# A gated recurrence with a mixture of experts: GpSimd's scatters are made to wait for steps of the recurrence

## The chip, the cores and the metric

One core of a Trainium2 chip. The metric is the device time of one execution in microseconds (us). Times of the kernel before: a median of 704.75 us over three runs (699.62 to 705.55).

## The reference

Input x is 32 sequences of 256 tokens with 128 values each. Everything is float32. First a recurrent block with a gate, then a mixture of eight experts of which each token takes two, and a shared expert; each block ends in a normalization.

```
xn = layernorm(x) * ln_w + ln_b
u  = xn @ Ws.T + bs + xn @ Wi.T + bi            # 16 values per token
h  = tanh(h @ A.T + u[t])                       # 256 steps, one after the other, 32 sequences at once
x1 = layernorm(x + (h_all @ Wo.T + bo) * sigmoid(xn @ Wg.T + bg) + x)

scores = softmax(x1 @ gate_w.T)                 # 8 experts
idx    = top_k(scores + gate_b, 2);  w = scores[idx]
expert(x) = silu((x @ w1 + b1) * (x @ w3 + b3)) @ w2 + b2      # 128 -> 176 -> 128
out = layernorm(x1 + sum over both experts of w * expert(x1) + shared_expert(x1))
```

## The kernel before

The 256 steps are cut into 16 tiles of 16 steps (512 tokens each). All five engines run through the same program counter n, a "slot": slot n from 0 to 255 holds step n of the recurrence, and everything else is put into slots by tables (AT, ROUTE, SLOT). An engine works through its own list in order; what stands in slot n on one engine isn't tied to slot n on another but by semaphores.

A step is one matmul on TensorE (L1263, into the PSUM tile pu) and one tanh on ScalarE (L637, into hT). Each tanh adds 1 to the semaphore h_ready, so h_ready is n when the steps 0 to n−1 are done; TensorE waits on it at L1262. Beside the steps the engines do the rest of each tile: statistics and normalization of the input (rstd_in, a power, is made by GpSimd at L539), the gate, the output projection, the second normalization into x1 (L1079 on VectorE), the router (VectorE, L824 to L920), and the shared expert.

Tokens of two tiles make a routing group: (0,1), (2,3), ..., (14,15). When a group is routed, GpSimd scatters its rows of x1 into the DRAM buffer xs, in which the tokens of an expert lie together. A row has 130 floats: the values, where its result goes (written by an iota at L575), and its weight. A group needs 2 tiles x 4 x 2 = 16 scatters of 128 rows each, one indirect DMA each (scatter_in, L541 to L553). The first scatter of a group waits for the group's weights (gain_ready), for the iotas and for the second copy of the rows; the others of the group wait for nothing, so GpSimd issues them as fast as its own list lets it. Which slot a scatter stands in is said by scatters(n) at L216: scatter i of a group stands in slot first + int(i / rate), where first is 16 times the group's later tile plus the table's "scatter" (77 for tiles up to 9, 71 for tile 11, 52 for 13, 34 for 15), and rate is RATE of the later tile, or 0.5 where RATE has none (tiles 1, 3, 5, 7).

From slot 250 on pages are worked on: 256 tokens of one expert each. Pages 0 to 32 come from tiles 0 to 9, the others from all the rest. SyncE loads a page from xs (L461) and the expert's weights (L466); the first page waits until all scatters of tiles 0 to 9 have landed (L454). TensorE transposes a page (L1345), then follow three matmuls, the gating on VectorE and ScalarE, two matmuls down, and GpSimd scatters the results into ys (scatter_out, L558). At the very end ys is summed with the shared expert's result and normalized.

What of the code is touched: RATE (L67) and the loop over slots in the GpSimd block (L576, L577).

Of the kernel before, what the change touches and what calls it, by code (L numbers as in the profile page):

```python
# [6 lines left out]
def rnn_gate_moe_block(nc, x, Ws, bs, Wi, bi, Wo, bo, Wg, bg, ln_w, ln_b, A,  # L7
# [4 lines left out]
    B, S, D = x.shape  # L12
    N = A.shape[0]
    E, _, H = w1.shape
    P = 128
    STEPS = 16
    TOK = B * STEPS
    Q = TOK // P
    TILES = S // STEPS
# [44 lines left out]
        13: dict(top=44, tanh=45, exp=46, score=46, best=47, take=47, choose=48, rank=49, place=50, weigh=50, count=50, table=50, sums=50, passed=50, pages=50, scatter=52),  # L64
        15: dict(top=28, tanh=28, exp=29, score=29, best=30, take=30, choose=31, rank=32, place=32, weigh=33, count=33, table=33, sums=33, passed=33, pages=33, scatter=34)}

    RATE = {9: 1, 11: 2, 13: 2, 15: 2}  # L67

    PAD_AT, PAGES_FROM = 276, 250
    LOOK = 4  # L70
# [15 lines left out]
    def routed(what, b):  # L86
        k = GROUPS[b][-1]
        return STEPS * k + ROUTE_LATE.get(k, ROUTE)[what]

    def event(what, n, after=0):  # L90
        found = [k for k in range(TILES) if at(what, k) == n - after]
        return found[0] if found else None
# [5 lines left out]
    def group_of(k):  # L98
        return next(b for b, tiles in enumerate(GROUPS) if k in tiles)
# [91 lines left out]
    def pages_at(what, n):  # L191
        return [(u, UNITS[u][2]) for u in stage(what, n) if UNITS[u][1] == "page"]

    def page_start(j):
        return UNITS[UNIT_OF_PAGE[j]][0]
# [3 lines left out]
    for j in range(sum(PAGES)):  # L199
        n = page_start(j) - LOOK  # L200
        if j >= NW:
            n = max(n, SLOT[UNIT_OF_PAGE[j - NW]]["down_too"])
        if j >= NX:
            n = max(n, SLOT[UNIT_OF_PAGE[j - NX]]["send"])
# [6 lines left out]
    def summed(n, after):  # L211
        return SUM_SLOT.get(n - after)
# [3 lines left out]
    def scatters(n):  # L216
        found = []
        for b, tiles in enumerate(GROUPS):
            first = routed("scatter", b)
            rate = RATE.get(tiles[-1], 0.5)  # L220
            if n >= first:
                found += [(b, i) for i in range(2 * Q * len(tiles)) if n == first + int(i / rate)]
        return found
# [4 lines left out]
    with ExitStack() as ctx:  # L228
# [6 lines left out]
        def sem(name):  # L235
            return ctx.enter_context(nc.semaphore(name))
# [113 lines left out]
        h_ps, h_ready, ho_ps, og_ready, ogT_ps = sem("h_ps"), sem("h_ready"), sem("ho_ps"), sem("og_ready"), sem("ogT_ps")  # L350
# [21 lines left out]
        def wait(eng, s, v):  # L372
            if v > 0:
                eng.wait_ge(s, v)
# [19 lines left out]
        def scattered(b):  # L394
            return 16 * 2 * Q * len(GROUPS[b])
# [10 lines left out]
        def _(sp):  # L406
# [62 lines left out]
            for n in range(BEGIN, END):  # L469
# [12 lines left out]
                for _, j, c in [load for load in loads if load[0] == n]:  # L482
                    load_page(j, c)
# [24 lines left out]
        @block.gpsimd  # L508
        def _(g):
            g.memset(ident[:, :], 0.0).then_inc(pool_step, 1)  # L510
            g.wait_ge(pool_step, 1)
            g.affine_select(out=ident[:, :], in_=ident[:, :], compare_op=ALU.not_equal, fill=1.0,
                            base=0, pattern=[[-1, P]], channel_multiplier=1).then_inc(id_made, 1)
            g.memset(neghalf[:, :], -0.5).then_inc(const_made, 1)

            g.wait_ge(const_made, 1)

            def constants():
                g.memset(bz[:, :, E:2 * E], FILLER)
                g.memset(best[:, :, 2:8], FILLER)  # L520
                g.memset(pad[:, :, 0:D], 0.0).then_inc(pad_made, 1)
                g.memset(pad[:, :, GAIN:ROW], 0.0).then_inc(pad_made, 1)
                g.iota(pad[:, :, DEST].bitcast(int32), pattern=[[1, HALF]], base=SLOTS_OUT, channel_multiplier=HALF).then_inc(pad_made, 1)
                g.iota(region_i[:, :], pattern=[[STRIDE // P, E]], base=0, channel_multiplier=0)
                g.iota(at_i[:, :], pattern=[[PAGE, max(PAGES)]], base=0, channel_multiplier=0)
                g.iota(start_i[:, :], pattern=[[1, E]], base=0, channel_multiplier=0)
                g.memset(lower[:, :, :], 1.0)
                g.memset(tri_f[:, :], 1.0).then_inc(pool_step, 1)
                g.wait_ge(pool_step, 2)
                g.affine_select(out=lower[:, :, :], in_=lower[:, :, :], compare_op=ALU.is_ge, fill=0.0,  # L530
                                base=0, pattern=[[1, E], [-1, E]], channel_multiplier=0)
                g.affine_select(out=tri_f[:, :], in_=tri_f[:, :], compare_op=ALU.is_ge, fill=0.0,
                                base=-1, pattern=[[1, P]], channel_multiplier=-1).then_inc(consts_set, 1)

            def rsqrt(w, turn):
                i = turn % NORMS[w]
                g.wait_ge(ve_ready[w], turn + 1)
                wait(g, normed[w], turn - NORMS[w] + 1)
                g.tensor_tensor(out=rstd[w][i][:, :], in0=ve[w][i][:, :], in1=neghalf[:, :], op=ALU.pow).then_inc(pool_r[w], 1)  # L539

            def scatter_in(b, i):  # L541
                t, rest = divmod(i, 2 * Q)
                c, q = divmod(rest, Q)
                k = GROUPS[b][t]
                if i == 0:
                    g.wait_ge(gain_ready, b + 1)
                    g.wait_ge(dest_made, GROUPS[b][-1] + 1)
                    for tile in GROUPS[b]:
                        g.wait_ge(second_copied[tile % NE], 16 * (tile // NE + 1))
                r = (k % NE) * 2 * Q + c * Q + q  # L550
                g.indirect_dma_start(out=xs[:, :],  # L551
                                     out_offset=bass.IndirectOffsetOnAxis(ap=place_i[b % NB][:, c, t * Q + q:t * Q + q + 1], axis=0),
                                     in_=x1[:, r, :], in_offset=None).then_inc(xs_scattered[b], 16)  # L553

            def scatter_out(j):
                g.wait_ge(evacuated, UNIT_OF_PAGE[j] + 1)
                for h in range(HALF):
                    g.indirect_dma_start(out=ys[:, :],  # L558
                                         out_offset=bass.IndirectOffsetOnAxis(ap=xp[j % NX][:, h, DEST:DEST + 1].bitcast(int32), axis=0),
                                         in_=yp[j % NY][:, h, :], in_offset=None,  # L560
                                         bounds_check=SLOTS_OUT - 1, oob_is_err=False).then_inc(y_scattered[j % NY], 16)

            for n in range(BEGIN, END):
                k = event("in_rstd", n)
                if k is not None:
                    rsqrt("in", k)
                if n == -12:
                    constants()
                k = event("second", n)
                if k is not None:  # L570
                    if k >= NE:
                        g.wait_ge(xs_scattered[group_of(k - NE)], scattered(group_of(k - NE)))
                    first = (k % NE) * 2 * Q
                    dest = x1[:, first:first + 2 * Q, DEST].bitcast(int32).rearrange("p (c q) -> p c q", c=2)
                    g.iota(dest, pattern=[[1, 2], [2, Q]], base=2 * TOK * k, channel_multiplier=2 * Q).then_inc(dest_made, 1)  # L575
                for b, i in scatters(n):  # L576
                    scatter_in(b, i)  # L577
                for u, j in pages_at("send", n):
                    scatter_out(j)
                k = summed(n, 4)  # L580
                if k is not None:
                    rsqrt("out", k)
# [797 lines left out]
```

## Time and profile before

| | us |
|---|---|
| median of three runs | 704.75 |
| lowest, highest | 699.62, 705.55 |
| the profiled execution | 702.56 |
| its span, first to last instruction | 700.5 |

The profile is of one execution, the one of 702.56 us. "Busy" is the time in which an engine executed something; PE is TensorE, ACT ScalarE, DVE VectorE, POOL GpSimd and SP SyncE. PEclk is the granted clock of TensorE as a share of 2.4 GHz; 0.50 is its other level, 1.2 GHz. In a row of the timeline the brackets at the end hold the idle time of the engine ahead of the instruction and what ended it: a line of another engine, "issue" where nothing shown was waited for, "remote" where the one that released it isn't known.

### The profile page before, as it was taken

How to read it: one execution, taken by the hardware profiler on the slowest of the kernel's cores; microseconds unless marked ns; L12 is line 12 of the kernel's file. 1: busy time of each engine (PE TensorE's matmuls, PEld its weight loads, DVE VectorE, ACT ScalarE, POOL GpSimd, SP SyncE). 2: the span in 40 equal slices, each digit the busy share in tenths (PEclk: the TensorE clock that was granted, in tenths of full speed). 3: DMA queues.
4: the chain of work that ended last, by engine and by line, in shares of the span. 5: the costliest groups of instructions: out<-in, count | busy, mean ns of one | idle time of the engine just before them, and what ended most of it. 6: DMA issues, size and time to landing. Idle time of an engine off the chain costs nothing.

```text
span 700.5 us, 11221 instructions
## 1 busy us (share of the span) xinstructions
PE 546.0 (78%) x2878; PEld 432.2 (62%) x2878; DVE 339.5 (48%) x1503; ACT 338.7 (48%) x870; POOL 303.1 (43%) x337
## 2 busy tenths in 40 slices
PE   5899998979798684738864865668989888888883
PEld 4567775767586563627753755556878776666541
DVE  6345874756546382506541373223444443344784
ACT  4557763646355351214532451335666655554465
POOL 3100034453627244352355436444555555556242
PEclk9979995968667685557976797679999999999997
DMA  2841122212212111336323333434555556540693
GB/s 82 193 156 40 41 78 67 68 49 63 75 50 64 43 50 35 107 106 180 106 83 100 108 110 122 145 85 139 156 163 154 157 165 171 168 132 23 219 353 149
DMA packets 58228, 79.81 MB, mean 114 GB/s; under 512 B 11182, under 2 KB 37803, under 8 KB 58166
## 3 DMA queue, kind: packets, MB, share of 16 engines
q1 hardware_dynamic: 48940, 61.64, 30.4%
q0 software_dynamic: 8640, 16.93, 7.0%
q8 instruction: 24, 0.39, 0.2%
q10 hardware_dynamic: 586, 0.53, 0.2%
q14 instruction: 38, 0.31, 0.2%
HBM read 47.85 MB, written 25.84 MB: 105 GB/s over the span
## 4 chain that ended last, share of the span: by engine, by line
PE 48%; another core or an unknown queue 16%; DVE 12%; issue 11%; ACT 7%; DMA 2%; SPq 1%; DVEq 1%; ACTq 1%; POOL 0%; POOLq 0%
PE pu L1263 10%; PE py L1208 5%; PE p L1191 5%; PE ph L1201 4%; PE py L1209 4%; PE p L1196 4%; PE pm L1322 2%; DVE z L1002 2%; ACT hT L637 2%; PE pt L1345 2%; DVE z L1007 1%; ACT t3a L616 1%; DMA weights<-ys 1%; DVE yp L1028 1%
## 5 line engine op out<-in xcount | busy, mean ns | idle before, releaser
L558 POOL DMA_INDIRECT ys<-yp,xp x142 | 139.8, 984 | 153.0 <-DVE yp L1028 117.6
L551 POOL DMA_INDIRECT xs<-x,place_i x128 | 124.7, 974 | 102.4 <-DVE x L919 67.7
L1263 PEld LDWEIGHTS pu<-hT,aT 128*128 128x128 f32 x512 | 99.1, 231 | 95.4 <-ACT hT L637 58.1
L637 ACT ACTIVATE hT<-pu,bu 16x32 f32<-16x32 f32 x256 | 78.7, 308 | 146.6 <-PE pu L1263 95.7
L1263 PE MATMUL pu<-hT,aT 128*128 128x32 f32 x512 | 113.0, 309 | 45.8 <-ACT hT L637 25.1
L628 ACT ACTIVATE hid<-z 128x512 f32<-128x512 f32 x103 | 64.7, 628 | 63.8 <-DVE z L1007 48.8
L1208 PE MATMUL py<-wp,hid 128*128 128x128 f32 x284 | 63.6, 309 | 33.5 <-DVE yp L1028 13.9
L1002 DVE SCALAR_TENSOR_TENSOR z<-p,wp,t3a 128x256 f32<-128x256 f32 x71 | 34.3, 483 | 97.1 <-ACT t3a L616 47.6
L1208 PEld LDWEIGHTS py<-wp,hid 128*128 128x128 f32 x284 | 51.0, 212 | 48.5 <-DVE yp L1028 19.7
L539 POOL TENSOR_TENSOR rstd_in<-ve_in,neghalf 128x4 f32<-128x4 f32 x16 | 16.4, 1024 | 105.8 <-DVE ve_in L773 105.6
L678 ACT ACTIVATE xpT<-pt 128x256 f32<-128x256 f32 x71 | 27.2, 383 | 68.3 <-remote 59.4
L1209 PE MATMUL py<-wp,hid 128*128 128x128 f32 x284 | 59.7, 295 | 0.0
L1201 PE MATMUL ph<-xpT,wp 128*128 128x256 f32 x142 | 48.0, 422 | 7.2 <-DVE z L1007 6.8
L1196 PE MATMUL p<-xpT,wp 128*128 128x256 f32 x142 | 48.0, 423 | 5.4 <-issue 5.4
L1191 PE MATMUL p<-xpT,wp 128*128 128x256 f32 x142 | 48.3, 425 | 4.9 <-issue 3.8
L1028 DVE TENSOR_TENSOR yp<-py,xp 128x256 f32<-128x256 f32 x71 | 29.6, 416 | 40.1 <-remote 30.3
L1209 PEld LDWEIGHTS py<-wp,hid 128*128 128x128 f32 x284 | 48.0, 212 | 0.0
L621 ACT ACTIVATE t3b<-ph,wp 48x256 f32<-48x256 f32 x71 | 33.4, 470 | 29.5 <-remote 16.5
L1208 PE MATMUL py<-weights,hid 128*128 128x128 f32 x128 | 30.6, 324 | 16.2 <-DVE yp L1028 14.2
L1345 PE MATMUL pt<-ident,xp 128*128 128x128 f32 x142 | 29.7, 293 | 16.7 <-ACT xpT L678 12.3
L1007 DVE SCALAR_TENSOR_TENSOR z<-ph,wp,t3b 48x256 f32<-48x256 f32 x71 | 33.8, 476 | 16.9 <-ACT t3b L621 9.9
L616 ACT ACTIVATE t3a<-p,wp 128x256 f32<-128x256 f32 x71 | 33.3, 469 | 15.0 <-remote 5.6
(251 smaller groups left out, 1036.1 us busy)
## 6 DMA issues: line engine op xcount, KB each, us to landing
wp<-packed SPq DMA_DIRECT2D x71, 320.0 KB
xp<-xs SPq DMA_DIRECT2D x71, 130.0 KB
weights<-ys SPq DMA_DIRECT2D x16, 512.0 KB, 5.0
xt<-in_L_attn_x SPq DMA_DIRECT2D x16, 256.0 KB, 3.0
x<-x SPq DMA_DIRECT2D x16, 256.0 KB, 2.6
packed<-weights SPq DMA_DIRECT2D x1, 2560.0 KB, 8.6
ys<-yp,xp POOLq DMA_INDIRECT x142
yb<-x SPq DMA_DIRECT2D x16, 128.0 KB, 2.4
```

The source lines that it names most:

```text
L551: g.indirect_dma_start(out=xs[:, :], out_offset=bass.IndirectOffsetOnAxis(ap=place_i[b % NB][:, c, t * Q + q:t * Q + q + 1], axis=0), in_= ...
L558: g.indirect_dma_start(out=ys[:, :], out_offset=bass.IndirectOffsetOnAxis(ap=xp[j % NX][:, h, DEST:DEST + 1].bitcast(int32), axis=0), in_= ...
L628: nc.scalar.activation(hid[u % NH][:, :], z[u % 2][:, :], ACT.Silu).then_inc(hid_ready, 1)
L637: nc.scalar.activation(hT[k % 2][0:N, c], pu[k % 2][0:N, c], ACT.Tanh, bias=bu[:, 0:1]).then_inc(h_ready, 1)
L1002: nc.vector.scalar_tensor_tensor(out=z[u % 2][:, 0:PAGE], in0=p1[:, 0:PAGE], scalar=packed_of(u)[:, BIAS:BIAS + 1], in1=t3a[u % 2][:, :], ...
L1191: nc.tensor.matmul(p3[:, 0:PAGE], w[:, W3A:W3A + P], src, start=True, stop=True).then_inc(w3_ps, 1)
L1196: nc.tensor.matmul(p1[:, 0:PAGE], w[:, W1A:W1A + P], src, start=True, stop=True).then_inc(w1_ps, 1)
L1201: nc.tensor.matmul(ph[:, 0:PAGE], w[:, WB:WB + P], src, start=True, stop=True).then_inc(wb_ps, 1)
L1208: nc.tensor.matmul(o, hid[u % NH][:, h * P:(h + 1) * P], w[:, W2A:W2A + D], start=True, stop=False)
L1209: ins = nc.tensor.matmul(o, hid[u % NH][:, PAGE + h * P:PAGE + (h + 1) * P], w[:, W2B:W2B + D], start=False, stop=True)
L1263: nc.tensor.matmul(pu[k % 2][:, step_cols(t)], aT[:, :], before, start=False, stop=True, skip_group_check=True).then_inc(h_ps, 1)
L1345: ins = nc.tensor.transpose(pt[:, h * P:(h + 1) * P], xp[j % NX][:, h, 0:D], ident[:, :])
```

## The change

Two edits. In slots below 256, each scatter but the first of its group waits until h_ready has reached the scatter's slot number, that is, until the steps before that slot are done. And the sixteen scatters of tiles 8 and 9 stand at 0.6 a slot instead of one a slot: in slots 221 to 246 instead of 221 to 236. Tiles 10 and 11 keep two a slot, in 247 to 254; the scatters of tiles 12 to 15 stand in slots from 260 on and have no new wait.

```
-    RATE = {9: 1, 11: 2, 13: 2, 15: 2}
+    RATE = {9: 0.6, 11: 2, 13: 2, 15: 2}
...
                 for b, i in scatters(n):
+
+                    if i and n < STEPS * TILES:
+                        g.wait_ge(h_ready, n)
                     scatter_in(b, i)
```

GpSimd, the list around the scatters of the first group (tiles 0 and 1), before. rstd_in is the power of the input's normalization for a later tile, x1 the rows that are scattered, place_i0 where they go:

```order
L551 DMA xs<-x1,place_i0 67840x130 [waits second_copied0,second_copied1,dest_made,gain_ready]
L551 DMA xs<-x1,place_i0 67840x130 x2
L575 IOTA x1 128x8
L551 DMA xs<-x1,place_i0 67840x130 x2
L539 TENSOR_TENSOR rstd_in1<-ve_in1,neghalf 128x4 [waits normed_in,ve_ready_in]
L551 DMA xs<-x1,place_i0 67840x130 x6
```

And in the changed kernel:

```order
L551 DMA xs<-x1,place_i0 67840x130 [waits second_copied0,second_copied1,dest_made,gain_ready]
L551 DMA xs<-x1,place_i0 67840x130 [waits h_ready] x2
L575 IOTA x1 128x8
L551 DMA xs<-x1,place_i0 67840x130 [waits h_ready] x2
L539 TENSOR_TENSOR rstd_in1<-ve_in1,neghalf 128x4 [waits normed_in,ve_ready_in]
L551 DMA xs<-x1,place_i0 67840x130 [waits h_ready] x6
```

Nothing has moved in this place; each of the scatters behind the first has a wait of its own. It is the same in the three groups after it.

GpSimd, the scatters of tiles 8 and 9 (place_i0 again, buffers are used in turn) and the first of tiles 10 and 11 (place_i1), before:

```order
L551 DMA xs<-x1,place_i0 67840x130 [waits second_copied0,second_copied1,dest_made,gain_ready]
L551 DMA xs<-x1,place_i0 67840x130 x4
L575 IOTA x1 128x8 [waits xs_scattered2]
L551 DMA xs<-x1,place_i0 67840x130 x11
L575 IOTA x1 128x8 [waits xs_scattered2]
L551 DMA xs<-x1,place_i1 67840x130 [waits second_copied2,second_copied3,dest_made,gain_ready]
```

And in the changed kernel:

```order
L551 DMA xs<-x1,place_i0 67840x130 [waits second_copied0,second_copied1,dest_made,gain_ready]
L551 DMA xs<-x1,place_i0 67840x130 [waits h_ready] x2
L575 IOTA x1 128x8 [waits xs_scattered2]
L551 DMA xs<-x1,place_i0 67840x130 [waits h_ready] x10
L575 IOTA x1 128x8 [waits xs_scattered2]
L551 DMA xs<-x1,place_i0 67840x130 [waits h_ready] x3
L551 DMA xs<-x1,place_i1 67840x130 [waits second_copied2,second_copied3,dest_made,gain_ready]
```

Two scatters have moved behind the iota of tile 12 and three behind the iota of tile 13. The other engines' lists are as they were.

## Rows read from the trace of the kernel before

**Rows 1.** The page's head: span and instructions.
```profile
span 700.5 us, 11221 instructions
```

**Rows 2.** Line L637, the tanh of each step: durations and starts, then idle time before it.
```profile
L637 ACT ACTIVATE hT<-pu,bu x256: 291/308/316, 12.6 to 328.4; 16x32 f32<-16x32 f32 x128
...
  PE pu L1263: 95.7, 173
  remote: 38.3, 11
```

**Rows 3.** Stretches of single tiles: start:end, length, busy time (x instructions), granted clock, DMA share.
```profile
core 0: us, PE busy (x) PEld busy (x) DVE busy (x) ACT busy (x) POOL busy (x), PEclk, DMA share, GB/s
...
84.60:98.10 13.50, 13.07 (x87) 9.97 (x87) 9.68 (x50) 9.51 (x31) 1.14 (x2) 1.00 0.17 50
98.10:118.50 20.40, 16.84 (x78) 11.79 (x78) 12.95 (x78) 9.56 (x30) 14.06 (x16) 0.75 0.24 76
118.50:134.40 15.90, 15.45 (x88) 12.85 (x88) 9.42 (x46) 9.56 (x31) 4.15 (x5) 0.79 0.18 54
...
252.10:284.50 32.40, 18.49 (x74) 15.05 (x74) 15.55 (x85) 8.30 (x28) 15.87 (x18) 0.60 0.15 46
```

**Rows 4.** Longer stretches, line L637 alone: length, busy time (x steps), granted clock.
```profile
57.70:98.10 40.40, 14.77 (x49) 1.00 0.17 50
98.10:252.10 154.00, 39.41 (x128) 0.75 0.19 59
252.10:293.10 41.00, 7.08 (x24) 0.58 0.20 61
293.10:328.70 35.60, 2.76 (x9) 0.62 0.50 142
```

**Rows 5.** Timeline of a run of three scatters: GpSimd's first and last, then ScalarE's tanh.
```profile
124.97 1.03 POOL L551 DMA_INDIRECT xs<-x,place_i  x1 [0.20 <-issue]
...
127.56 0.96 POOL L551 DMA_INDIRECT xs<-x,place_i  x1 [0.30 <-issue]
...
126.32 0.31 ACT L637 ACTIVATE hT<-pu,bu 16x32 f32<-16x32 f32 x1 [0.18 <-PE pu L1263]
...
127.13 0.31 ACT L637 ACTIVATE hT<-pu,bu 16x32 f32<-16x32 f32 x1 [0.27 <-PE pu L1263]
...
127.94 0.31 ACT L637 ACTIVATE hT<-pu,bu 16x32 f32<-16x32 f32 x1 [0.27 <-PE pu L1263]
128.76 0.31 ACT L637 ACTIVATE hT<-pu,bu 16x32 f32<-16x32 f32 x1 [0.51 <-issue]
```

**Rows 6.** Timeline of a run of sixteen: GpSimd, then ScalarE's tanh, then VectorE.
```profile
251.97 0.95 POOL L551 DMA_INDIRECT xs<-x,place_i  x1 [19.41 <-DVE x L919]
...
258.32 0.16 POOL L575 IOTA x<- 128x8 int32 x1
...
271.29 0.95 POOL L551 DMA_INDIRECT xs<-x,place_i  x1 [0.30 <-issue]
...
261.34 0.31 ACT L637 ACTIVATE hT<-pu,bu 16x32 f32<-16x32 f32 x1 [2.30 <-PE pu L1263]
...
267.08 0.31 ACT L637 ACTIVATE hT<-pu,bu 16x32 f32<-16x32 f32 x1 [5.20 <-remote]
...
274.84 0.31 ACT L637 ACTIVATE hT<-pu,bu 16x32 f32<-16x32 f32 x1 [7.22 <-remote]
...
272.73 0.38 DVE L765 BATCH_NORM_AGGREGATE mv_mid<-stats_mid 128x2 f32<-128x6 f32 x4 [5.20 <-remote]
```

**Rows 7.** Timeline of ScalarE, tanh of steps 247, 251, 252 and 255.
```profile
294.02 0.31 ACT L637 ACTIVATE hT<-pu,bu 16x32 f32<-16x32 f32 x1 [0.74 <-issue]
...
313.38 0.29 ACT L637 ACTIVATE hT<-pu,bu 16x32 f32<-16x32 f32 x1
...
318.80 0.31 ACT L637 ACTIVATE hT<-pu,bu 16x32 f32<-16x32 f32 x1
...
328.39 0.31 ACT L637 ACTIVATE hT<-pu,bu 16x32 f32<-16x32 f32 x1
```

**Rows 8.** Timeline, the first page's load and transposes; the page's median landing of a copy.
```profile
288.92 0.38 SPq L461 DMA_DIRECT2D xp<-xs  x1
...
302.82 0.67 PE L1345 MATMUL pt<-ident,xp 128*128 128x128 f32 x2
...
x<-x SPq DMA_DIRECT2D x16, 256.0 KB, 2.6
```

**Rows 9.** The page's costliest groups: rstd_in on GpSimd.
```profile
L539 POOL TENSOR_TENSOR rstd_in<-ve_in,neghalf 128x4 f32<-128x4 f32 x16 | 16.4, 1024 | 105.8 <-DVE ve_in L773 105.6
```

## The prediction

> **What bounds the kernel now.** I read the page's head first, for the span, 700.5 us [rows 1], then the line of the recurrence, L637: 256 tanh instructions, one per step, from 12.6 to 328.4 us, and ScalarE stood idle before them 95.7 us for TensorE and 38.3 us for a "remote" that the trace can't name [rows 2]. So nearly half of the span is one serial chain (tanh, matmul, tanh), and behind it lies the page phase (328.7 to 700.5), which this change doesn't touch. What the chain costs per step decides what the change is worth.
>
> Next the table by stretches, one tile (16 steps) each [rows 3]. A tile without scatters takes 13.5 us, and TensorE's granted clock is 1.00 there, the 2.4 GHz level. The tile with the first thirteen scatters takes 20.4 us with no more instructions (30 on ScalarE for 31, 78 on TensorE for 87), at clock 0.75: part of it ran at the 1.2 GHz level. The next, with four scatters, takes 15.9, still at 0.79, and the one in which sixteen scatters run together 32.4, at clock 0.60. The same with L637 alone gives the steps [rows 4]: 48 steps in 40.4 us before the first scatter (0.842 us each; the x counts one that lies on the edge), 128 in 154.0 us, then 23 in 41.0, then 9 in 35.6. DMA isn't short: the share in the slow stretches is 0.15 to 0.24.
>
> What a scatter does to a step is seen by holding two stretches of the timeline side by side. A run of three, back to back: the first issues at 124.97, the third at 127.56, and the tanh rows beside them start at 126.32, 127.13, 127.94, 128.76, 0.81 or 0.82 us apart, which is the quiet pace [rows 5]. So three in a row cost nothing. A run of sixteen: 251.97 to 271.29, 1.29 us apart. There the tanh rows start at 261.34, 267.08 and 274.84, with 5.20 and 7.22 us of idle time before the last two; VectorE waits 5.20 us between a statistics instruction and the one that reads it, which needs nothing from any other engine [rows 6]. All engines but GpSimd stand still together, the longer the longer the run, and they go on soon after the run's last scatter. I take this as a backlog: something that each scatter fills and that empties a little slower than 1.29 us per scatter. What it is, no row names.
>
> One rule of the Trainium skill speaks against this reading. "SBUF — State Buffer", section "Who interferes with whom", says that DMA never contends with a compute engine and that PE and ACT never wait on anyone; only VectorE and GpSimd share a port pair. By it the pauses would belong to something else, and spacing the scatters would return nothing. The 7.22 us before a tanh while GpSimd scatters don't agree with it, but it has a rival of its own below.
>
> **The change part by part.** (1) The wait. Sixteen scatters of a group stand at every second step from 77 steps after the group's later tile begins; so far only GpSimd's own work and the next rstd_in (which needs VectorE) held them, so they ran in clumps. Now each but the group's first waits for its step: 2 steps of 0.842 us, 1.68 us per scatter instead of 1.29. Excess so far: from 98.1 to 293.1 us there are 195.0 us for 151 steps, which at 0.842 would be 127.1; so 67.9 us, on the 80 scatters of the first five groups, 0.85 us each. Bounds for what remains: nothing (the run of three: no cost at all) and all of it or a little more (0.96 us, the whole duration of a scatter, from every one). I take a tenth, 6.8 us, because [rows 5] is the row nearest to a spaced scatter, and because the pacing regulates itself: if a step is late, the next scatter is late too. Gain 61.1 us. Part of it is the clock, which fell in the pauses and was slow to come back: the tile with only four scatters still pays 2.4 us at 0.79 [rows 3]. With no pause it has no reason to fall.
>
> (2) Rate 0.6 for tiles 8 and 9. Their sixteen scatters stood one a step from step 221 to 236, now to 246, at 1.67 steps (1.40 us) each. That is the tightest spacing with a wait that binds, only 0.11 us over the burst's; it is contained in the tenth above, and a rival below takes it as failed.
>
> (3) The scatters of tiles 10 and 11, two a step in steps 247 to 254. At 0.84 to 1.3 us per step the wait can't bind at first, as a scatter alone takes 1.29. From step 250 on, pages are worked on in the same steps, and a step takes (328.39 − 318.80)/3 = 3.2 us [rows 7]; from there two a step are one per 1.6 us. In the trace the four steps from 294.02 to 313.38 took 19.4 us; two plain ones of 0.842 and two page steps of 3.2 would be 8.1. Of the excess of 11.3 us I take half, 5.6, as the wait binds in half of these steps; bounds 0 and 11.3.
>
> (4) What becomes late. SyncE loads the first page only when all scatters of tiles 0 to 9 have landed. So far the load went out at 288.92, and TensorE transposed that page at 302.82, 13.9 us later [rows 8], a cover that the pauses made. Now the last scatter can't go before step 246 is done: 0.96 us for it, landing by 2.6 after (an estimate from the x copy's 2.6 us from issue to landing, the nearest transfer), then the load, again 2.6: 6.2 us after step 246. TensorE, which works in order, reaches the transposes three steps later, 2.5 us, and waits 3.7 us with the recurrence behind it, once. Bounds: 0 (steps 247 to 250 stay slow) and 6.2. I take 3.7.
>
> (5) What is queued behind the new waits on GpSimd: the next scatters, the iota of a later tile, and rstd_in (1.02 us each [rows 9]). rstd_in comes one step after a scatter's step, so it starts at most a scatter's time late; VectorE wants it eight steps (6.7 us) after its place. A tile asks of GpSimd 8 × 1.29 + 1.02 + 0.16 for an iota [rows 6], 11.5 us of 13.5, so it keeps up. For rows of x1 that are written again eight tiles later, the last scatter of a group stands 36 steps ahead of the first write. All of this I cost at nothing; if rstd_in were late by a full scatter it would still be hidden. The wait itself goes into the 0.30 us between two scatters.
>
> The sum: −61.1 − 5.6 + 3.7 = −63.0 us, from the profiled execution's 702.56 us (2.1 over its span): 639.6, say 640. The median of the runs shown, 704.75, lies 2.2 above that execution; I leave the forecast at the execution's level.
>
> **The rivals.** (a) Half. The backlog empties more slowly than one scatter per 1.68 us, so every pair of steps still pays. For: the trace has no long even row of scatters, and three may be too few to fill anything. Against: the pauses end soon after a run, so what was filled empties quickly. Half of 67.9 remains, gain 34.0, nothing from (3), 3.7 lost: 672. (b) Only the 0.5 rate helps: 1.40 us is too tight, and tiles 8 and 9 keep their burst's excess, 41.0 − 23 × 0.842 = 21.6 us. It replaces the tenth for 23 steps: 640 + 19 = 659. (c) No change. The scatters are bystanders, and the pauses come from VectorE's routing chain and the clock after it, which stand in the same steps. For: the pauses of four groups fall on the same steps of their tiles. Against: the same chain of the first group, which meets no scatter, runs within the 48 quiet steps. Gain 0, price (4): 702.56 + 3.7 = 706. This is also the outcome by the rule quoted above. (d) Slower. Each scatter takes its 0.96 us from the other engines, short runs are free only because there is slack that fills again in the pauses between clumps, and an even row of scatters never lets it fill. Then 80 × 0.96 = 76.8 us instead of 67.9, 8.9 more, and 3.7 for the page: 715. It decides from 0.85 us per paced scatter on. For: a run's damage grows with its length. Against: nothing shows a cost in the first three.
>
> **How the numbers follow.** Forecast 0.62, (a) 0.12, (b) 0.10, (c) 0.09, (d) 0.07. The range: below, everything of (1) and (3) and no price, 67.9 + 11.3 = 79.2, is 623; above, I go over (b) and (a) to 680, so that (c) and (d) and a little beside are left out. Within 1% is what a measurement of this kernel can hardly tell from no change: faster by more 0.84 (forecast, a, b), within 0.09 (c), slower by more 0.07 (d).
>
> **What would show it.** Right: tiles with scatters in 13.5 to 14.5 us at a granted clock near 1.00; scatters 1.6 to 1.7 us apart, each right behind a tanh; L637's last start near 266 us; no idle time over 2 us before a tanh up to step 246; one wait of TensorE for the first page. Wrong: pauses of all engines although scatters stand 1.6 us apart (a, d), pauses only from step 221 on (b), or the same pauses in the same steps (c). And if the page phase, 371.8 us now, changes by more than a few us, something is in it that I haven't seen.

## The result, and the profile after

| | us |
|---|---|
| changed kernel, median of ten runs | 657.29 (647.88 to 661.05) |
| kernel before, ten runs on the same chip | 704.91 (699.29 to 710.75) |
| ratio, with its 95% interval | 0.9274 [0.9222, 0.9326] |
| its profiled execution | 653.12 |
| forecast | 640, range 623 to 680 |

The change is 7.3% faster. The ratio, here and in the experiments, is taken over the fast executions alone, those less than 1.5% above the fastest of the same kernel (five of the ten here, with a median of 653.73 us). The direction and the order of size were as forecast; 13.5 us of the forecast gain, counted between the two profiled executions (653.12 against 639.6), didn't come, and the median of the ten lies 17.3 us above the forecast. Line numbers of the changed kernel behind L576 are 3 higher: the tanh is L640, the step's matmul L1266, the page's transpose L1348.

The head of the page of the changed kernel answers to [rows 1]:

```profile
span 651.4 us, 11221 instructions
```

The group of the tanh, as in [rows 2]; the last of the lines shown stands under "who waited for it":

```profile
L640 ACT ACTIVATE hT<-pu,bu x256: 292/308/313, 12.8 to 278.9; 16x32 f32<-16x32 f32 x128
...
  PE pu L1266: 78.2, 159
...
  remote: 7.3, 4
...
  POOL xs L551: 48.4, 51
```

The "remote" time, 38.3 us before, is 7.3, and the last tanh starts at 278.9 instead of 328.4. The last line is new: GpSimd waits 48.4 us for a tanh ahead of its scatters, in 51 waits. The same stretches as in [rows 4], by the same steps (48 to 95; 96 to 223; 224 to 246; 247 to 255), L640 alone:

```profile
58.10:98.50 40.40, 14.78 (x48) 1.00 0.17 50
98.50:221.10 122.60, 39.46 (x128) 0.90 0.24 74
221.10:248.80 27.70, 7.10 (x24) 0.75 0.21 66
248.80:279.30 30.50, 2.78 (x9) 0.67 0.57 158
```

154.0 us have become 122.6, 41.0 have become 27.7, and the last nine steps 30.5 instead of 35.6. The clock is 0.90 where it was 0.75, and not 1.00. (Below, the recurrence is mostly cut after step 220 instead, where the scatters of tiles 8 and 9 begin.) By tiles, as in [rows 3]: the first two with scatters, and tile 14:

```profile
98.50:113.50 15.00, 13.11 (x78) 9.65 (x78) 12.63 (x76) 9.60 (x30) 10.61 (x12) 1.00 0.28 84
113.50:128.30 14.80, 13.94 (x88) 10.91 (x88) 10.18 (x50) 9.65 (x30) 8.61 (x10) 0.91 0.25 77
221.10:239.80 18.70, 15.03 (x74) 12.16 (x74) 15.06 (x85) 8.32 (x27) 11.33 (x13) 0.82 0.20 62
```

20.4 and 15.9 us have become 15.0 and 14.8, 32.4 has become 18.7. What is still over 13.5 is seen in the timeline of the first group, first GpSimd, then the tanh rows beside it:

```profile
98.34 1.21 POOL L551 DMA_INDIRECT xs<-x,place_i  x1 [8.34 <-DVE x L922]
...
103.71 0.96 POOL L551 DMA_INDIRECT xs<-x,place_i  x1 [0.31 <-issue]
...
111.32 0.96 POOL L551 DMA_INDIRECT xs<-x,place_i  x1 [0.87 <-ACT hT L640]
112.94 0.98 POOL L551 DMA_INDIRECT xs<-x,place_i  x1 [0.67 <-ACT hT L640]
...
118.88 1.04 POOL L539 TENSOR_TENSOR rstd_in<-ve_in,neghalf 128x4 f32<-128x4 f32 x1
...
103.09 0.31 ACT L640 ACTIVATE hT<-pu,bu 16x32 f32<-16x32 f32 x1 [0.18 <-issue]
105.54 0.31 ACT L640 ACTIVATE hT<-pu,bu 16x32 f32<-16x32 f32 x1 [1.82 <-remote]
...
112.36 0.31 ACT L640 ACTIVATE hT<-pu,bu 16x32 f32<-16x32 f32 x1 [0.51 <-PE pu L1266]
113.18 0.31 ACT L640 ACTIVATE hT<-pu,bu 16x32 f32<-16x32 f32 x1 [0.51 <-PE pu L1266]
...
121.38 0.31 ACT L640 ACTIVATE hT<-pu,bu 16x32 f32<-16x32 f32 x1 [0.51 <-issue]
123.23 0.31 ACT L640 ACTIVATE hT<-pu,bu 16x32 f32<-16x32 f32 x1 [0.83 <-PE pu L1266]
```

The group's first scatter is released late, by VectorE. The steps of the next ones are then already done, their waits let them through, and five run back to back from 98.34 to 103.71; the tanh behind them comes 2.45 us after the one before. From 106 to 118 eight scatters stand 1.6 to 1.8 us apart, each waiting for a tanh, and the steps keep their 0.81 to 0.83. Then the power holds GpSimd for 1.04 us, the next two scatters go close together to catch up, and a step takes 1.85. A wait on a step says how early a scatter may go, not how far it must stay behind the last one.

The end of the recurrence answers to [rows 6 to 8]:

```profile
247.89 0.96 POOL L551 DMA_INDIRECT xs<-x,place_i  x1 [1.24 <-ACT hT L640]
249.16 0.96 POOL L551 DMA_INDIRECT xs<-x,place_i  x1 [0.30 <-issue]
...
252.12 0.01 SPq L461 DMA_DIRECT2D xp<-xs  x1
...
253.11 0.31 ACT L640 ACTIVATE hT<-pu,bu 16x32 f32<-16x32 f32 x1 [0.72 <-issue]
...
254.59 0.67 PE L1348 MATMUL pt<-ident,xp 128*128 128x128 f32 x2
...
260.54 0.96 POOL L551 DMA_INDIRECT xs<-x,place_i  x1 [0.30 <-issue]
...
263.67 0.31 ACT L640 ACTIVATE hT<-pu,bu 16x32 f32<-16x32 f32 x1 [1.77 <-remote]
```

The last scatter of tiles 8 and 9 and the ten of tiles 10 and 11 that follow it at two a step run together, eleven in a row from 247.89 to 260.54, and in them the step from 253.11 to 263.67 takes 10.56 us. The first page's load goes out at 252.12, and its transposes start 2.5 us later with no idle time ahead of them. The page phase is as long as before:

```profile
279.30:651.40 372.10, 281.77 (x1493) 227.65 (x1493) 162.20 (x569) 181.73 (x394) 185.45 (x188) 0.88 0.48 146
```

372.1 us against 371.8. So the whole 49.1 us of span came from the recurrence: 44.6 from steps 96 to 246 (195.0 to 150.3 by the ends of the tanh rows) and 5.2 from steps 247 to 255 (35.65 to 30.45), with 0.4 lost before step 96 and 0.4 in the page phase. A profile shows one execution: in another one of the same kernel (at the end of the experiments) steps 96 to 246 took 160.2 us instead of 150.3, so a difference of a few us between two single profiles isn't clear of that spread.

### The profile page after: what moved, and what is told of

Same layout as the page of the kernel before. It is cut to its first block, busy times and chain, and to the rows that moved or that the text cites. A ratio compares the mean times of both kernels' runs of the same rounds, so it can differ in the third digit from the quotient of the medians.

```text
span 651.4 us, 11221 instructions
## 1 busy us (share of the span) xinstructions
PE 520.6 (80%) x2878; PEld 413.5 (63%) x2878; DVE 339.3 (52%) x1503; ACT 339.8 (52%) x870; POOL 304.0 (47%) x337
## 4 chain that ended last, share of the span: by engine, by line
PE 43%; another core or an unknown queue 14%; DVE 13%; issue 12%; ACT 9%; DMA 4%; SPq 3%; DVEq 1%; ACTq 1%; POOL 0%; POOLq 0%
PE pu L1266 10%; PE py L1211 5%; PE p L1194 4%; PE py L1212 4%; DVE z L1005 3%; PE p L1199 3%; PE ph L1204 3%; ACT t3a L619 2%; DMA weights<-ys 2%; DVE z L1010 2%; ACT xpT L681 2%; ACT t3b L624 2%; PE pm L1325 1%; PE pm L1282 1%
## 5 line engine op out<-in xcount | busy, mean ns | idle before, releaser
L551 POOL DMA_INDIRECT xs<-x,place_i x128 | 125.4, 980 | 92.3 <-ACT hT L640 48.4
L1266 PEld LDWEIGHTS pu<-hT,aT 128*128 128x128 f32 x512 | 89.0, 212 | 66.6 <-ACT hT L640 51.9
L640 ACT ACTIVATE hT<-pu,bu 16x32 f32<-16x32 f32 x256 | 78.9, 308 | 98.0 <-PE pu L1266 78.2
L1266 PE MATMUL pu<-hT,aT 128*128 128x32 f32 x512 | 107.1, 297 | 20.8 <-ACT hT L640 16.9
L1211 PE MATMUL py<-wp,hid 128*128 128x128 f32 x284 | 62.9, 307 | 35.6 <-DVE yb L1026 18.2
L539 POOL TENSOR_TENSOR rstd_in<-ve_in,neghalf 128x4 f32<-128x4 f32 x16 | 16.4, 1026 | 77.7 <-DVE ve_in L776 77.1
L1348 PE MATMUL pt<-ident,xp 128*128 128x128 f32 x142 | 29.5, 292 | 14.1 <-issue 10.7
L1010 DVE SCALAR_TENSOR_TENSOR z<-ph,wp,t3b 48x256 f32<-48x256 f32 x71 | 33.7, 475 | 13.4 <-ACT t3b L624 7.5
```

The costliest lines, as they stand in the source:

```text
L551: g.indirect_dma_start(out=xs[:, :], out_offset=bass.IndirectOffsetOnAxis(ap=place_i[b % NB][:, c, t * Q + q:t * Q + q + 1], axis=0), in_= ...
L640: nc.scalar.activation(hT[k % 2][0:N, c], pu[k % 2][0:N, c], ACT.Tanh, bias=bu[:, 0:1]).then_inc(h_ready, 1)
L1010: nc.vector.scalar_tensor_tensor(out=z[u % 2][0:REST, PAGE:2 * PAGE], in0=ph[0:REST, 0:PAGE], scalar=packed_of(u)[0:REST, BIAS + 2:BIAS + ...
L1211: nc.tensor.matmul(o, hid[u % NH][:, h * P:(h + 1) * P], w[:, W2A:W2A + D], start=True, stop=False)
L1266: nc.tensor.matmul(pu[k % 2][:, step_cols(t)], aT[:, :], before, start=False, stop=True, skip_group_check=True).then_inc(h_ps, 1)
```

## The experiments

The theory behind the prediction ("backlog"): scatters 1.27 us apart fill something that all other engines then wait for, and at a larger distance it empties in time. Its rivals: the scatters are bystanders and the routing chain on VectorE makes the pauses; the wait helps as such (alignment to a tanh, or an idle GpSimd), not the distance; a busy GpSimd is what hurts, whatever it does. Every time below is compared through its ratio to the kernel before on the same chip, as chips differ by up to 10 us; the lengths of stretches are those of one profiled execution each.

**The wait without the rate.** The changed kernel, with tiles 8 and 9 again at one a step.

```
-    RATE = {9: 0.6, 11: 2, 13: 2, 15: 2}
+    RATE = {9: 1, 11: 2, 13: 2, 15: 2}
```

> The changed kernel with tiles 8 and 9 back at one scatter a step (the waits stay). Backlog theory (each scatter fills something that empties a little slower than one per 1.29 us and faster than one per 1.63 us): a step of 0.81 us is shorter than a scatter, so GpSimd works these sixteen back to back again, but can't run ahead of the steps; steps 221 to 246 take 32 to 40 us instead of 27.7, the time is 5 to 12 us over the changed kernel's. If the rate of these tiles doesn't matter: within 2 us of the changed kernel.

Ratio 0.9409 [0.9333, 0.9486]: some 9 us lost against the change; the interval lies just above the change's, and overlaps that of its second measurement (0.9282, below). The trace shows where: steps 221 to 246 take 37.7 us instead of 30.1, the rest of the recurrence the same within 1.0. (The page phase, 368.6 instead of 372.1, comes from another chip; the changed kernel itself had 365.5 on a third.) Eleven scatters in a row are back, from 221.42 to 234.45, and so are the pauses:

```profile
234.45 0.96 POOL L551 DMA_INDIRECT xs<-x,place_i  x1 [0.31 <-issue]
...
230.48 0.31 ACT L640 ACTIVATE hT<-pu,bu 16x32 f32<-16x32 f32 x1 [1.98 <-issue]
235.70 0.31 ACT L640 ACTIVATE hT<-pu,bu 16x32 f32<-16x32 f32 x1 [4.68 <-remote]
```

One scatter a step is less than the 1.27 us that a scatter takes, so there the wait doesn't bind.

**The rate without the wait.** The kernel before with `RATE = {9: 0.6, ...}` alone.

> The kernel before with the second edit alone: tiles 8 and 9 at 0.6 a slot, and no waits. Backlog theory: a slot binds GpSimd to nothing, so the sixteen scatters still run 1.27 to 1.29 us apart as soon as the first may go; only the two iotas fall earlier among them. Ratio to the kernel before 0.99 to 1.01, and steps 221 to 246 as slow as before (about 41 us). If the order of the list alone were worth something, 0.98 or less.

Ratio 0.9998 [0.9964, 1.0032]; steps 221 to 246 take 43.5 us (43.4 before). Alone the table is worth nothing; behind the wait it is worth the 7.6 us of the experiment above (5.3 against the changed kernel's other profile).

**The wait at a rate that can't bind.** The changed kernel with `RATE.get(tiles[-1], 1)` in place of 0.5: the first four groups at one a step.

> The changed kernel with the scatters of the first four groups at one a step in place of one every second step; every scatter still waits for its step. Backlog theory: a step takes 0.82 us and a scatter 1.27, so the wait never binds after the first few, sixteen scatters run together in steps 77 to 92 after each group, and the pauses return, worse than before, as in before the list at one every second slot broke the runs with the powers: about 10 us more for each of four groups than in the changed kernel, ratio 0.98 to 1.06. If it were the wait as such, or the alignment to a tanh, that helps: 0.92 to 0.95 as with the change.

Ratio 0.9892 [0.9827, 0.9957]. The wait is there for every scatter, and nine go back to back from 97.58 to 108.00 with a pause in their midst:

```profile
104.10 0.31 ACT L640 ACTIVATE hT<-pu,bu 16x32 f32<-16x32 f32 x1 [1.15 <-PE pu L1266]
109.14 0.31 ACT L640 ACTIVATE hT<-pu,bu 16x32 f32<-16x32 f32 x1 [4.50 <-remote]
```

Steps 96 to 220 take 162.7 us, more than the 151.6 of the kernel before, where the list at every second slot had let the powers break the runs. What is won is in steps 221 to 246, where the rate stays 0.6: 29.6 us instead of 43.4. So the wait as such isn't what helps, nor is alignment to a tanh.

**Distance by work, not by waits.** The changed kernel, where each wait gives way to two fills of a scratch tile on GpSimd.

```
                     if i and n < STEPS * TILES:
-                        g.wait_ge(h_ready, n)
+                        for width in (2 * P, P // 4):
+                            wait(g, spaced, filled[0])
+                            g.memset(spacer[:, 0:width], 0.0).then_inc(spaced, 1)
+                            filled[0] += 1
```

> The changed kernel with each wait for a step replaced by two fills of a scratch tile on GpSimd ahead of the scatter, so that scatters stand about 1.7 us apart, tied to no step, and GpSimd has hardly any idle time between them. Backlog theory: the spacing alone is what counts, time within 10 us of the changed kernel, runs of spaced scatters without pauses. If GpSimd's idle time is what the others need: the pauses of the kernel before in full, near 700 us. If it is the alignment with the tanh that helps: also near 700 us.

Ratio 0.9112 [0.903, 0.9194], faster than the change itself. GpSimd is hardly idle in this stretch, and the scatters stand 1.63 us apart:

```profile
109.99 0.97 POOL L552 DMA_INDIRECT xs<-x,place_i  x1 [0.15 <-issue]
110.96 0.51 POOL L582 MEMSET spacer<- 128x256 f32 x2
111.62 0.97 POOL L552 DMA_INDIRECT xs<-x,place_i  x1 [0.15 <-issue]
```

Its stretches of L644 (the tanh here): to step 220, to 246, to 255.

```profile
98.60:209.30 110.70, 38.60 (x126) 0.97 0.27 81
209.30:240.40 31.10, 8.00 (x26) 0.70 0.21 67
240.40:260.30 19.90, 2.77 (x10) 0.87 0.84 231
```

Six of the tiles 6 to 13 take 13.4 to 13.5 us, the quiet pace, another 14.0. Neither an idle GpSimd nor a tanh is needed; what helps is a distance that the list itself guarantees, after a late release and after a power too. Steps 221 to 246 gain nothing by it: 31.1 us, 30.1 in the changed kernel. Steps 247 to 255 fall to 19.9 us, and step 251 to 1.40, as tiles 10 and 11 are spaced as well. Tile 12 still takes 18.2 us with three steps of 1.7 to 2.2, 18.1 in the kernel with all of x1's scatters spaced (below) and 13.4 in the one with the pages' results spaced too, where tile 10 takes 15.5: why, stays open.

**Twelve scatters alone.** The kernel before; at step 39, where no routing and no scatter stands, GpSimd also scatters twelve times 128 rows into unused rows behind ys.

```
+                if n == EXTRA_AT:
+                    g.wait_ge(extra_made, 1)
+                    g.wait_ge(h_ready, n)
+                    for s in range(EXTRA):
+                        g.indirect_dma_start(out=ys[:, :], out_offset=bass.IndirectOffsetOnAxis(ap=extra_i[:, s:s + 1], axis=0),
+                                             in_=ident[:, :], in_offset=None).then_inc(extra_done, 16)
```

> The kernel before with twelve more scatters in tiles 2 and 3 (from step 39 on), where no group is routed: 128 rows of 128 values each into rows of the result buffer that nobody reads. Backlog theory: steps 39 to 57, 15.2 us in the quiet kernel, take 5 to 12 us longer, the first four or five scatters cost nothing, and the granted clock falls. If the pauses belong to the routing chain on VectorE, and scatters only stand beside it: less than 0.5 us longer.

```profile
52.54 1.18 POOL L577 DMA_INDIRECT ys<-ident,extra_i  x1 [1.91 <-ACT hT L647]
...
66.64 0.95 POOL L577 DMA_INDIRECT ys<-ident,extra_i  x1 [0.30 <-issue]
...
54.75 0.29 ACT L647 ACTIVATE hT<-pu,bu 16x32 f32<-16x32 f32 x1
56.27 0.31 ACT L647 ACTIVATE hT<-pu,bu 16x32 f32<-16x32 f32 x1 [0.87 <-PE pu L1273]
...
62.72 0.31 ACT L647 ACTIVATE hT<-pu,bu 16x32 f32<-16x32 f32 x1 [1.16 <-PE pu L1273]
66.96 0.31 ACT L647 ACTIVATE hT<-pu,bu 16x32 f32<-16x32 f32 x1 [3.93 <-remote]
```

From the end of step 39 to that of step 57 it takes 27.3 us, 15.2 in the kernel before: 12.1 us for twelve scatters, just over the 12 that were expected at most. The first three cost next to nothing here either (expected were four or five); then one step takes 1.53 us, and the longest 4.24. TensorE's granted clock, 1.00 from 52 to 56 us, is 0.50 from 67 to 75 us, behind the pauses. The routing chain isn't in these steps, so it isn't the cause. The kernel ran once (704.7 us), and the length of the whole isn't used.

**Fourteen powers alone.** The same place, with fourteen powers (L539's operation) instead of the scatters.

> The kernel before with fourteen more powers on GpSimd, some 15 us without a break from step 39 on, into a scratch tile and without any transfer. Backlog theory: less than 0.5 us longer on steps 39 to 57, since no scatter is issued. If a busy GpSimd is what holds the others up: as with the twelve scatters, 5 us or more.

```profile
49.58 13.70 POOL L574 TENSOR_TENSOR extra<-ident,neghalf 128x4 f32<-128x4 f32 x14 [0.92 <-ACT hT L643]
...
56.06 0.31 ACT L643 ACTIVATE hT<-pu,bu 16x32 f32<-16x32 f32 x1 [0.51 <-PE pu L1269]
56.88 0.31 ACT L643 ACTIVATE hT<-pu,bu 16x32 f32<-16x32 f32 x1 [0.51 <-PE pu L1269]
```

The same eighteen steps take 15.2 us (one execution too). A GpSimd that is busy for 13.7 us costs the recurrence nothing; of GpSimd's work it is the transfers that cost.

**A smaller distance.** The kernel of the fills, with the larger one half as wide (P for 2 * P).

> The kernel of the spaced scatters (waits replaced by fills on GpSimd) with the larger fill half as wide, so that scatters stand an estimated 1.45 us apart instead of 1.63. If the backlog empties at about one scatter per 1.4 us or faster, nothing comes back: ratio 0.905 to 0.92. If it empties at one per 1.5 to 1.6 us, the long rows of eight scatters leave a small backlog at their end, 1 to 3 us for a tile: ratio 0.92 to 0.95.

Four executions from 640.3 to 655.6 us, 0.92 of the kernel before by the medians, too wide a spread for an interval, so that the time alone doesn't tell this kernel from the one of the wider fills. The distance came out at 1.52 us, not the estimated 1.45:

```profile
108.26 0.96 POOL L552 DMA_INDIRECT xs<-x,place_i  x1 [0.16 <-issue]
...
109.78 0.96 POOL L552 DMA_INDIRECT xs<-x,place_i  x1 [0.16 <-issue]
```

Steps 96 to 220 take 118.4 us, 7.7 more than at 1.63 us. Tiles 6 and 7 keep 13.5, but tile 8 takes 20.1 and tile 13 17.4 (and tile 9 15.8), tile 8 with steps of 1.60, 2.27 and 2.14. So the distance at which rows are free lies above 1.52 us in this execution; as tile 12 paid at 1.63 us in two kernels of three, no edge is fixed.

**A later start.** The change's residue is the catching up, so I moved the groups' scatters three slots back (`scatter=80` for 77), to where the first is no longer late.

> The changed kernel with the scatters of the first four groups starting three steps later (80 instead of 77 after the later tile's begin). In the changed kernel the first scatter is late by some two steps (it waits for the weights), and the first three to five of a group go back to back to catch up; a step of 2.1 to 2.5 us follows. Backlog theory: that clump and its slow step go, 1.3 to 1.6 us in each of four groups and a little clock, 5 to 9 us less than the changed kernel. If the slow step belongs to what else stands there (the power on GpSimd, statistics on VectorE): no change within 2 us.

Ratio 0.9347 [0.9264, 0.9431]: nothing gained, a miss. The first run of five is gone, but the power now comes behind the group's third scatter, the next three follow at 107.92, 109.25 and 110.52, and the step beside them takes 2.17; other tiles show the same. The catching up moved from one place to the other.

**Tiles 10 and 11 at 0.6 a step.** `RATE = {9: 0.6, 11: 0.6, 13: 2, 15: 2}` in the changed kernel.

> The changed kernel with the scatters of tiles 10 and 11 at 0.6 a step instead of two a step (steps 247 on). In the changed kernel eleven scatters go back to back from 247.9 to 261.5 us and step 251 takes 10.56 us. Backlog theory: no such run any more, step 251 falls to 5 us or less, 4 to 8 us less than the changed kernel. If that step waits for the first pages' loads: it stays at 9 us or more, no change within 2 us.

Step 251 falls from 10.56 to 3.40 us, and steps 247 to 255 from 30.45 to 22.20, so it was those scatters that step 251 had waited beside, and not a page. But the ratio is 0.9343 [0.9272, 0.9415], no better than the change: the gain of 4 to 8 us that was expected in the time isn't there. The later scatters now stand among those of the pages' results, in runs such as the twelve from 287.25 to 301.29, and the page phase takes 373.1 us, where three other kernels on this chip took 367.8 to 369.1. Whether a few us are won stays open.

**All of x1's scatters spaced.** The kernel of the fills, with fills in the page phase too and tiles 12 to 15 at one a slot (`if i:` in place of `if i and n < STEPS * TILES:`, `13: 1, 15: 1`).

> The version with two fills ahead of each scatter of x1 (no wait for a step), now for the tiles 12 to 15 too, which stand at one a step instead of two. Backlog theory: the runs of ten to sixteen in the page phase, beside which other engines pause 5 to 9 us, get shorter; the page phase falls by 5 to 15 us from 368, the time to 615 to 630 us where the version with fills up to step 255 alone had a ratio of 0.911. If the page phase is bound elsewhere: within 3 us of that version, or slower by what the later scatters hold up.

Ratio 0.8877 [0.881, 0.8945], the fastest of all, better than both kernels.

```profile
262.20:614.90 352.70, 278.30 (x1493) 219.10 (x1493) 162.62 (x569) 181.70 (x395) 203.70 (x255) 0.93 0.51 154
```

The page phase, 367.8 us in the kernel of the fills and 365.5 in the changed kernel on this chip, falls to 352.7: scatters of x1 in a row had cost time there too.

**The pages' results spaced too.** The same fills ahead of each scatter into ys (in scatter_out, before the wait for the page).

> The kernel with all scatters of rows of x1 spaced by fills, and the same two fills ahead of every scatter of a page's results into ys too. Backlog theory: the pauses of 4 to 6 us that are left in the page phase (325 to 339 and 353 to 375 us, where scatters of both kinds alternate) go, 5 to 10 us in all; the fills cost nothing as GpSimd waits there for the pages. Ratio to the kernel before 0.865 to 0.885, against 0.888 without. If GpSimd becomes the limit in the page phase, or if those pauses are waits for a page: 0.885 to 0.90.

Ratio 0.9587 [0.9512, 0.9662]: a miss, and a dear one. The chain that ended last, by engine, and GpSimd's costliest row:

```profile
POOL 56%; issue 19%; PE 11%; DMA 5%; DVE 4%; SPq 2%; ACT 1%; POOLq 1%; ACTq 0%; DVEq 0%
...
L564 POOL DMA_INDIRECT ys<-yp,xp x142 | 140.0, 986 | 88.8 <-issue 88.8
```

A scatter into ys now takes 0.98 us, 0.53 for the fills and 0.60 ahead of its issue, 2.1 us; 142 of them are 298 us, in a page phase that has grown to 413.1. GpSimd has become what the end waits for (56% of that chain, 0% in the kernel without these fills); there the scatters into ys stood 1.29 us apart, mostly in runs of two, four or six, between which GpSimd waited for VectorE, mostly for about 2 us. Up to step 255 this kernel is no slower than the one without (259.3 against 262.2 us).

**The changed kernel once more**, on another chip:

> The changed kernel itself, to have it on the same chip as the others of this call. Ratio to the kernel before near 0.927; L640's steps up to 246 in about 150 us from step 95 on, step 251 near 10 us.

Ratio 0.9282 [0.9213, 0.9351], the gain again. Its profile didn't come out as expected: it is of the slowest of the five executions (654.96 us, the others 642.96 to 647.07), and steps 96 to 246 take 160.2 us in it, 9.9 more than in the first profile. Step 251 takes 10.79.

## Why the prediction was right, and where not

What bounds the kernel: right. The recurrence alone changed, and the page phase stayed within 0.4 us on the same chip, as the last sentence of the forecast asked.

The cause, a backlog of scatters against bystanders: right, now shown by the twelve scatters where no chain is (12.1 us), the powers that cost nothing, and the kernel that has no waits and gains more. The rule of the Trainium skill quoted in the prediction ("SBUF — State Buffer", "Who interferes with whom") doesn't agree: TensorE's and ScalarE's steps do wait here, a step up to 4.24 us, beside transfers that GpSimd starts. The rule is about ports, and no run shows that a port is what they wait for; what the runs refute is the outcome that the prediction drew from it, that spacing returns nothing. What fills up isn't shown by any run; the backlog is a name for what the rows do. The scatters' own packets, at least, don't pile up: in the records of the trace of the twelve scatters, those of the first begin 1.75 us after its start and those of the last 1.53 us after, and from the fourth on each scatter's packets are through in 0.34 us.

Term (1), the wait, is the one that was mis-sized: "I take a tenth", 6.8 us, because "the pacing regulates itself". 23.2 us remained (150.3 for 151 steps that at the quiet pace take 127.1), a third of the 67.9, and the gain was 44.6 instead of 61.1. The step that failed is the second reason. It holds for a late recurrence, not for a late GpSimd: where the first scatter of a group or the power holds the list up, the waits behind it have passed already. 14.5 of the 23.2 us lie in ten steps over 1.4 us, and most of the rest in the steps of 1.01 to 1.28 us, nearly all of them behind these; the granted clock is 0.50, the 1.2 GHz level, where they are 1.28 (from 126 to 131 us, for one).

15.0 of the 23.2 us lie in steps 96 to 220, and there the fills show the crowding to be most of it: 110.7 us against 120.2. The other 8.2 us, in steps 221 to 246, aren't shown to be the crowding, as the three kernels with fills at 1.63 us take 31.1, 29.1 and 28.5 us there against the 30.1. Two of the ten long steps lie there in all of these kernels and in the kernel before: step 228 at 2.4 to 2.9 us and step 230 at 2.1 to 2.9. In the changed kernel VectorE makes the list of pages at step 228 (L972 to L991), and TensorE and ScalarE wait for its next results, 1.6 us each; at step 230 TensorE waits 1.2 us for another of its results (og). So the 67.9 us, which the prediction put on the scatters as a whole, held some of VectorE's own work; how much of the 8.2 us that is stays open.

The first reason, the row of three, held for scatters that are spaced.

Term (2), the rate, was counted within (1), and there it held: 0.6 a step costs less than one a step, 5 to 8 us by the traces and some 9 by the ratios, and without the wait it gains nothing.

Term (3), tiles 10 and 11: forecast 5.6, and steps 248 to 251 gained 5.5 (19.36 us in [rows 7], now 13.91 from the tanh at 249.76 to that at 263.67). But the mechanism was another, and the size came by luck. I had it spread as a wait that binds in half the steps; in fact the wait bound in none of the ten behind 247.89. Steps 248 to 250 gained 6.5 us (9.85, now 3.35), as the run had only begun beside them, and step 251 took 1.1 more than before (10.56 for 9.49).

Term (4), the first page: 3.7 forecast, nothing measured, its lower bound. The term took the last scatter to wait for the end of step 246; its wait is for the steps before that one, and it went at 247.89, behind step 245. From it to the load it took 4.2 us and from there to the transposes 2.5, where 3.6 and 2.6 were forecast. But steps 247 to 250 took 1.03 to 1.28 us each, at a granted clock of 0.50 (from 248.8 to 253.4 us), which gave the load its cover.

Term (5), the queue behind the waits on GpSimd: no engine waited longer for a power or an iota than before, as said (VectorE 3.4 us for three powers, in both). What I had left out is the other direction: the power delays the scatters, and they then crowd.

Sum: 16.5 too much in (1) and (2), 3.3 too little in (3) and (4) together, and under 1 us elsewhere make the 13.5.

The rivals: (a), half, fell: at 1.63 us, 64 spaced scatters cost 5.4 us over 125 steps, most of it in tile 12, so not every pair pays. (b) gave 659, and the median of 657 lies nearer to it than to the forecast, but by accident: its place, steps 224 to 246, kept 8.3 us of excess (27.7 us for 23 steps) and not 21.6, and the rest lay in the tiles that it held healed. (c) and (d) fell with the time.

Of the marks: scatters right behind a tanh were there 51 times, of 90 that have a wait; the clock near 1.00 and the tiles of 13.5 to 14.5 us weren't (0.90, and 14.7 to 17.0 for tiles 6 to 13); idle time over 2 us before a tanh came once up to step 246, 2.64 us. The last tanh started at 278.9 us and not near 266, and the one wait of TensorE for the first page didn't come.

## What to carry to other kernels

When a queue of small transfers slows other engines, look in the timeline for runs of them back to back, and price a run by its length and not a transfer by its duration. A wait on progress elsewhere only caps how far ahead the issuer may run; if the distance between two transfers is what counts, put work of that length between them in the issuer's own list, so that it holds after a delay too. Do it only where the issuer has the time: where GpSimd is the one that the end waits for, the same filler costs more than the runs.

## What the runs showed of the hardware

Scatters of 128 rows on GpSimd, 1.27 us apart, make the steps of TensorE and ScalarE pause from about the fourth on: 12.1 us for twelve; beside the run of sixteen VectorE paused too [rows 6]. At 1.63 us apart rows of eight cost nothing in most tiles, at 1.52 two of eight tiles paid 3.9 and 6.6 us and a third 2.3; fourteen powers of 0.98 us in a row cost nothing. How many are free seems to depend on what went before: two close together stood beside a step of 1.85 us behind a row at 1.6 us (step 122, in both profiles of the changed kernel; 0.93 in the kernel of the fills, where the power stands in the same place), where three were free after a pause [rows 5]. After most pauses the steps run at 1.03 to 1.28 us for several more; the granted clock is 0.50 from 126 to 131 us, where they are 1.28, and 1.00 in the quiet stretch, where they are 0.81 or 0.82.
